# A cross attention of 128 keys with 16 heads of 16: scores in both directions, on 32-row and 32-column parts of TensorE

## What was changed

The keys are written once for all tiles as two copies, one of the even and one of the odd heads (`kx2`), with zeros in place of the others, so that 32 rows hold one head's keys and its neighbour's zeros. The scores are computed twice. The first pass (`queries_keys`) has queries as rows and serves only for the maxima; it is 8 matmuls of 32 rows. The maxima are turned, and the second pass (`keys_queries`) has keys as rows; 16 matmuls of 32 rows are each followed by one that adds the negative maximum, so the exponential needs no bias, covers four heads in one instruction and needs no turn. The values, with a column of ones for the sums, are multiplied into 32-column parts (`values5`), and the result is turned once. GpSimd no longer spreads keys nor rounds weights: ScalarE and VectorE round them, and GpSimd adds the outputs to `x`. The loop goes by single tiles and is written out. `wkv` arrives turned from the host, queries are computed turned, and the addition of `bp` waits for the quantised `x`.

```diff
+            pool.wait_ge(sem("x4_added"), NT + 1)
+            nc.gpsimd.memset(vpad[:].rearrange("p t h d -> p (t h d)"), 0.0).then_inc(sem("prep5_pool"), 1)
+            nc.gpsimd.memset(n4[:].rearrange("p u n -> p (u n)"), 0.0).then_inc(sem("prep5_pool"), 1)
+            pool.wait_ge(sem("prep5_pool"), 1)
+            nc.gpsimd.memset(vpad[:, :, :, 16:17], 1.0).then_inc(sem("prep5_pool"), 1)
+            pool.wait_ge(sem("scale5_ready"), 1)
+            nc.gpsimd.tensor_tensor(sdiag[:], cst["ident"].unsqueeze(1).to_broadcast([P, NT, P]),
+                                    xsc[:, 1, :].unsqueeze(2).to_broadcast([P, NT, P]), ALU.mult).then_inc(sem("prep5_pool"), 1)
             pool.wait_ge(sem("w5_loaded"), 112)
-            pool.wait_ge(sem("xn_ready"), 5 * NT)
-            nc.gpsimd.tensor_tensor(x[:], x[:], bp5[:].unsqueeze(1).to_broadcast([P, NT, D]), ALU.add).then_inc(sem("x_biased"), 1)
-            pool.sem_inc(sem("s5_psum"), 8)
-            pool.wait_ge(sem("prep5_ready"), 6)
...
-            def spread_keys(i, u):
-                for c in range(DC):
-                    pool.wait_ge(sem("s5_psum"), i * 8 + (4 * u + 4))
-                    nc.gpsimd.tensor_tensor(kx[:, u, c], k5T[:, c, bass.ds(i * 2 + u, 1), :].to_broadcast([P, 8, P]),
-                                            cst["head16"].unsqueeze(2).to_broadcast([P, 8, P]), ALU.mult).then_inc(sem("kx_ready"), 1)
...
-
-            for i in range(NT // 2):
-                for u in range(2):
-                    spread_keys(i, u)
-                if i == 0:
-                    pool.wait_ge(sem("w6_scale"), 1)
-                if i < 3:
-                    ternary(i, 2 * i)
+            pool.wait_ge(sem("xi_ready"), 1)
+            nc.gpsimd.tensor_tensor(x[:], x[:], bp5[:].unsqueeze(1).to_broadcast([P, NT, D]), ALU.add).then_inc(sem("prep5_pool"), 1)
+            pool.wait_ge(sem("prep5_pool"), 5)
+            for t in range(NT):
+                pool.wait_ge(sem("ot_ready"), t + 1)
+                nc.gpsimd.tensor_tensor(x[:, t, :], x[:, t, :], ot[:, t % 2, :], ALU.add).then_inc(sem("x5_added"), 1)
...
-                nc.scalar.copy(wkvT[:, k, :], bank[k][:]).then_inc(sem("prep5_ready"), 1)
-            deviation(5)
...
+                for par in range(2):
+                    nc.scalar.activation(kx2[:, c, 4 * half:4 * half + 4, par, :], bank[k][:].rearrange("p (t s) -> p t s", t=4), ACT.Identity,
+                                         bias=bkm[:, c, par:par + 1], scale=cst["parity"][:, par:par + 1]).then_inc(sem("prep5_act"), 1)
...
+            def most_turned(p):
+                act.wait_ge(sem("nT_psum"), p + 1)
+                nc.scalar.copy(n4s[:, p % 2, :], bank[0][:, 0:P]).then_inc(sem("nT_ready"), 1)
+
+            def exps5(p):
+                if p >= 2:
+                    act.wait_ge(sem("pv5_psum"), p - 1)
+                for r in range(4):
+                    act.wait_ge(sem("sT5_psum"), 4 * p + r + 1)
+                    nc.scalar.activation(pT5[:, p % 2, r].rearrange("p j s -> p (j s)"), bank[4 + r][:], ACT.Exp).then_inc(sem("exp5_ready"), 1)
+
+            def sums_out(p):
+                act.wait_ge(sem("pv5_psum"), p + 1)
+                nc.scalar.copy(oTs[:, p % 2, :], bank[4][:]).then_inc(sem("oTs_ready"), 1)
+
+            def outputs5(p):
+                act.wait_ge(sem("oiT_psum"), p + 1)
+                nc.scalar.copy(oiT[:, p % 2].rearrange("p c s -> p (c s)"), bank[5][:, 0:P].bitcast(BF16)).then_inc(sem("oiT_ready"), 1)
+
+            for p in range(NT):
+                most_turned(p)
+                exps5(p)
+                sums_out(p)
+                if p >= 1:
+                    outputs5(p - 1)
+                if p in (0, 1):
+                    magnitudes(p + 1)
+                if 3 <= p < 6:
+                    ternary_rounded(p - 3)
...
+            def project_head(p):
+                dve.wait_ge(sem("o_psum"), p + 1)
+                heads = bank[1][:].rearrange("p (h d) -> p h d", h=H4)
+                then(nc.vector.reciprocal(i5[:, p % 2, :].unsqueeze(2), heads[:, :, 16:17]))
+                nc.vector.tensor_tensor(o5[:, p % 2, :].rearrange("p (h d) -> p h d", h=H4), heads[:, :, 0:16],
+                                        i5[:, p % 2, :].unsqueeze(2).to_broadcast([P, H4, 16]), ALU.mult).then_inc(sem("o5_read"), 1)
...
+                half, c = k // 2, k % 2
+                dve.wait_ge(sem("prep5_act"), half + 11)
+                dve.wait_ge(sem("prep5_psum"), k + 9)
+                nc.vector.tensor_tensor(q5r[:, 2 * k:2 * k + 2, :].rearrange("p t s -> p (t s)"), bank[(2, 3, 6, 7)[k]][:],
+                                        sx5[:, 4 * half:4 * half + 4, :].rearrange("p t s -> p (t s)"), ALU.mult).then_inc(sem("q5r_ready"), 1)
...
+            def most(p):
+                for r in range(4):
+                    dve.wait_ge(sem("s5_psum"), 4 * p + r + 1)
+                    if r == 0 and p >= 2:
+                        dve.wait_ge(sem("nT_ready"), p - 1)
+                    nc.vector.tensor_reduce(n4[:, p % 2, 32 * r:32 * r + 4], bank[r][:].rearrange("p (h n) -> p h n", h=4), AX.X, ALU.max,
                                             negate=True).then_inc(sem("n5_ready"), 1)
-                    if j == 2:
-                        if before is not None:
-                            project(before, 1)
-                        slot_values(i, 1)
-                    if j == 7 and before is not None:
-                        add_outputs5(before)
-                    if j % 2:
-                        copy_p5T_even(i, j - 1)
-                project(i, 0)
-
-            pair5(0, None)
-            with dve.Fori(0, NT // 2 - 1) as i:
-                pair5(i + 1, i)
-            project(NT // 2 - 1, 1)
...
+            def add_output5(p):
+                dve.wait_ge(sem("out5_psum"), p + 1)
+                if p >= 2:
+                    dve.wait_ge(sem("x5_added"), p - 1)
+                nc.vector.scalar_tensor_tensor(ot[:, p % 2, :], bank[3][:, 0:D], osc[:, p, 1:2], ewb[:], ALU.mult, ALU.mult).then_inc(sem("ot_ready"), 1)
+
+            def ternary(w):
+                dve.wait_ge(sem("w6_rounded"), w + 1)
+                then(nc.vector.tensor_scalar(fi[:, w, :], fw[:, w, :], -ROUND, 1.0, ALU.add, ALU.min))
+                nc.vector.tensor_scalar(fi[:, w, :], fi[:, w, :], -1.0, None, ALU.max).then_inc(sem("w6_ternary"), 1)
+
+            dve.wait_ge(sem("prep5_pool"), 2)
+            dve.wait_ge(sem("prep5_act"), 10)
+            for p in range(NT + 2):
+                if p < NT:
+                    most(p)
+                if p >= 2:
+                    add_output5(p - 2)
+                if 1 <= p <= NT:
+                    project_head(p - 1)
+                    project_rest(p - 1)
+                if p == 2:
+                    dve.wait_ge(sem("w6_psum"), 1)
+                    then(nc.vector.tensor_scalar(fws[:, 2, :], bank[2][:, 0:3], 1.0 / (1024 * D), EPS, ALU.mult, ALU.add))
+                    nc.vector.reciprocal(fws[:, 3, :], fws[:, 2, :]).then_inc(sem("w6_scale"), 1)
+                if 4 <= p < 7:
+                    ternary(p - 4)
...
+            def queries_keys(p):
+                pe.wait_ge(sem("prep5_act"), 14 if p < 4 else 16)
+                if p == 0:
+                    pe.wait_ge(sem("q5r_ready"), 4)
+                    pe.wait_ge(sem("v5_ready"), 4)
+                if p >= 1:
+                    pe.wait_ge(sem("n5_ready"), 4 * p)
+                    pe.wait_ge(sem("nT_ready"), p)
+                if p >= 2:
+                    pe.wait_ge(sem("o5_read"), p - 1)
+                if p >= 3:
+                    pe.wait_ge(sem("ot_ready"), p - 2)
                 for c in range(DC):
+                    for r in range(4):
+                        rows = slice(32 * r, 32 * r + 32)
+                        last = nc.tensor.matmul(bank[r][:, D * c:D * c + D], q5T[rows, c, p, :], kx2[rows, c, p].rearrange("p a s -> p (a s)"), start=True, stop=True)
+                        if c == DC - 1:
+                            last.then_inc(sem("s5_psum"), 1)
+
+            def turn_most(p):
+                pe.wait_ge(sem("n5_ready"), 4 * p + 4)
+                nc.tensor.transpose(bank[0][:, 0:P], n4[:, p % 2, :], ident).then_inc(sem("nT_psum"), 1)
+
+            def keys_queries(p):
+                pe.wait_ge(sem("nT_ready"), p + 1)
+                if p >= 1:
+                    pe.wait_ge(sem("oTs_ready"), p)
+                if p >= 2:
+                    pe.wait_ge(sem("oiT_ready"), p - 1)
+                for j in range(4):
+                    c, par = j // 2, j % 2
+                    for r in range(4):
+                        rows = slice(32 * r, 32 * r + 32)
+                        nc.tensor.matmul(bank[4 + r][:, P * j:P * j + P], kx2[rows, c, p, par, :], q5T[rows, c, p, :], start=True, stop=False)
+                    for r in range(4):
+                        rows = slice(32 * r, 32 * r + 32)
```

(192 more changed lines are left out.)

159 lines of the change are left out of this document (34 added, 125 removed).

## What the kernel has to compute

```
q = _qdq(x) @ _qdq(wq).T + bq
kv = cond @ wkv.T + bkv
k, v = jnp.split(kv, 2, axis=-1)
q = q.reshape(B, N, H, Dh)                 # H = 16 heads, Dh = 16
k = k.reshape(B, M, H, Dh)
v = v.reshape(B, M, H, Dh)
attn = jax.nn.softmax(jnp.einsum('bnhd,bmhd->bhnm', q, k) * scale, axis=-1)
o = jnp.einsum('bhnm,bmhd->bnhd', attn, v).reshape(B, N, C)
out = _qdq(o) @ _qdq(wp).T + bp
```

## The kernel as it stood

| what | value |
|---|---|
| time, median of 3 runs | 884.95 us (883.24 to 885.09) |
| span of the profiled execution | 896.7 us |
| PE busy | 671.8 us (75%) |
| DVE busy | 527.2 us (59%) |
| ACT busy | 344.6 us (38%) |
| POOL busy | 317.1 us (35%) |
| last addition of the fourth stage starts | 644.69 us |
| first copy of the fifth stage's loop starts | 681.09 us |
| last scaling of the fifth stage's outputs starts | 823.98 us |

### One profiled run, no edit

The page is one execution under the profiler, slowest core; times in us unless marked ns, Lnnn a source line. Parts: engine busy times, 40 slices in busy tenths (PEclk is TensorE's granted clock), DMA queues, the critical chain, the costliest instruction groups (busy, mean ns, idle before and its releaser), DMA issues.

```text
span 896.7 us, 12741 instructions
## 1 busy us (share of the span) xinstructions
PE 671.8 (75%) x3876; PEld 471.4 (53%) x3878; DVE 527.2 (59%) x1035; ACT 344.6 (38%) x967; POOL 317.1 (35%) x271
## 2 busy tenths in 40 slices
PE   4729895341999999955799999998867574977465
PEld 3327442330788888954535555566545353555233
DVE  4885999664455555515314434355587858467785
ACT  2403301422333333322335455466445241544544
POOL 2450587554000000024078465471156928110000
PEclk9959998555999999985599999999989766687787
DMA  9740002556411111144000000000120000000000
GB/s 332 261 141 0 1 0 94 168 176 209 107 48 47 47 47 47 37 121 144 1 0 1 1 0 0 0 0 1 52 89 0 1 0 1 0 0 0 0 18 29
DMA packets 35713, 49.81 MB, mean 56 GB/s; under 512 B 3032, under 2 KB 26784, under 8 KB 35424
## 3 DMA queue, kind: packets, MB, share of 16 engines
q1 hardware_dynamic: 33152, 41.26, 14.5%
q0 software_dynamic: 2528, 8.13, 2.5%
HBM read 38.37 MB, written 11.01 MB: 55 GB/s over the span
## 4 chain that ended last, share of the span: by engine, by line
PE 60%; DVE 20%; ACT 8%; issue 5%; POOL 3%; DMA 2%; another core or an unknown queue 1%; SPq 0%; DVEq 0%; ACTq 0%; POOLq 0%
PE bank L1500 13%; PE bank L1513 4%; PE bank L1617 4%; PE bank L1616 3%; PE bank L1671 3%; PE bank L1803 3%; POOL sorted_rows L469 3%; PE bank L1638 2%; PE bank L1821 2%; ACT sm L689 2%; PE bank L1388 2%; DVE qk L902 2%; PE bank L1431 2%; PE bank L1432 2%; ACT s5m L773 2%
## 5 line engine op out<-in xcount | busy, mean ns | idle before, releaser
L644 ACT ACTIVATE hf<-bank,be 128x256 f32<-128x256 f32 x120 | 50.5, 472 | 86.3 <-PE bank L1500 72.3
L1500 PE MATMUL bank<-h,wsp 128*128 128x256 f16 x720 | 81.3, 273 | 2.1 <-DVE h L1054 1.4
L475 POOL DMA_INDIRECT yg<-expert_rows,pos x16 | 15.6, 975 | 185.7 <-DMA expert_rows<-yb 181.1
L1500 PEld LDWEIGHTS bank<-h,wsp 128*128 x720 | 69.6, 98 | 12.0 <-issue 3.8
L773 ACT ACTIVATE s5m<-bank,n 128x128 f32<-128x128 f32 x128 | 45.4, 370 | 75.4 <-DVE n L1252 75.3
L1052 DVE CAST h<-hf 128x512 f16<-128x512 f32 x60 | 25.6, 427 | 65.1 <-ACT hf L644 63.6
L1803 PE MATMUL bank<-kx,q5s 128*128 128x512 f32 x64 | 43.7, 784 | 21.7 <-DVE q5s L1247 21.7
L457 POOL TENSOR_TENSOR kvp<-xnT,cxT 128x512 f32<-128x512 f32 x32 | 34.8, 1110 | 47.6 <-DVE xnT L881 39.6
L1157 DVE SCALAR_TENSOR_TENSOR sm<-bank,const 128x512 f32<-128x512 f32 x32 | 22.1, 691 | 50.1 <-PE bank L1638 50.1
L485 POOL TENSOR_TENSOR rq<-qs,const 128x256 f32<-128x256 f32 x32 | 23.2, 726 | 78.3 <-ACT qs L695 78.2
L559 ACT CAST wsp<-wraw 128x2048 f16<-128x2048 f32 x12 | 22.6, 1899 | 73.1 <-DMA wraw<-in_L_ffn_W 73.1
(11 more groups left out here) (300 smaller groups left out, 1631.1 us busy)
## 6 DMA issues: line engine op xcount, KB each, us to landing
wraw<-in_L_ffn_W SPq DMA_DIRECT2D x16, 512.0 KB, 4.5
wraw<-in_L_ffn_W SPq DMA_DIRECT2D x8, 1024.0 KB, 5.4
sorted_rows<-early POOLq DMA_DIRECT2D x2, 1920.0 KB, 14.0
xg<-sorted_rows SPq DMA_DIRECT2D x15, 256.0 KB, 2.8
expert_rows<-yb SPq DMA_DIRECT2D x15, 256.0 KB, 2.2
tapR<-in_kpad SPq DMA_DIRECT2D x16, 128.0 KB, 6.7
x<-in_x SPq DMA_DIRECT2D x1, 1024.0 KB, 5.9
cx<-in_ctx SPq DMA_DIRECT2D x1, 1024.0 KB, 10.0
```

The source lines that it names most:

```text
L644: last = nc.scalar.activation(hf[:, p, SLOTS * k:SLOTS * k + SLOTS], bank[2 * (layer - 1) + p][:, SLOTS * k:SLOTS * k + SLOTS], ACT.Gelu, ...
L1500: last = nc.tensor.matmul(b[:, SLOTS * (f % 2):SLOTS * (f % 2) + SLOTS], w[a_][:, c, P * f:P * f + P], inp[:, b_, c, :], start=(c == 0 and ...
```

## A guess before measuring

The prediction took the 143 us loop to be bound by waits along fixed orders, no engine being busy over 98.36 us. Gains of 55 us in the loop and 6 in the preparation gave 885 - 61 = 824 us, range 804 to 850.

## Timing with the edit

The kernel now needs 8.4% less time.

| | before | after |
|---|---|---|
| time, median (4 runs each) | 885.02 us (883.24 to 886.83) | 812.56 us (807.41 to 815.32) |
| ratio after to before | | 0.9162 (95% interval 0.9108 to 0.9215) |
| span of the profiled execution | 896.7 us | 813.4 us (its own time 815.32 us) |

The kernel is 72.5 us faster. The two spans differ by 83.3 us, of which 12.0 us lie ahead of the change, where both kernels are alike: that part took 645.0 us in the trace of before and 633.0 us in that of after. So the comparison goes by stretches of the trace, not by the spans.

The account below looks back on a forecast made before the run.

Parts of the forecast that it names:

- Row parts run side by side: Loop's score passes: four 32-row parts overlap as 64-column halves do, so 128 columns cost 0.24 us, a second pass 1.9.
- The prediction's way to slower: Loop: 32-row parts run one after another, 56 matmuls in a row a tile; loop about 180 us, kernel near 915; slower 0.04.
- GpSimd and VectorE hold each other up, and taking the rounding away helps: Loop: VectorE's quantising takes 7.07 us while GpSimd rounds at 7125 ns an instruction, so they share something; no separate gain given.
- A loop of 88 us in place of 143: Loop: 64 us for eight tiles, about 10 for weights, 14 for filling and draining; a gain of 55 us.
- the sum of the parts: One loop tile: second pass 1.9, exponentials 2.4, last values 0.5, copy 0.6, turned maxima 0.3, signalling about 1; together 6.7 us.
- The surcharge to 8 for a low clock: Loop: a tile's 6.7 us taken as 8 because the clock is low at times, so 64 us for eight tiles.
- Weights' magnitudes and rounding: Loop: weight magnitudes and rounding, now on ScalarE and VectorE, add about 10 us.
- Filling and draining: Loop: its filling and draining add 14 us to the eight tiles.
- Six us off the preparation: Preparation of 36 us: addition to x leaves VectorE's 8.47 us burst, wkvT copies go, values' matmuls stand bare; 6 us less.
- After the loop: no change expected: Rest of the kernel after the loop: the prediction gave it no term; its 61 us cover only loop and preparation.

## Afterwards

### Why the prediction was right, and where its sizes were off

The forecast was 824 us with a range of 804 to 850; 812.56 us were measured.

*Row parts run side by side: right.* The prediction expected matmuls that use different 32-row parts of TensorE to run at the same time, as matmuls into 64-column halves do in the fourth stage. In the new kernel four 128-column matmuls on 32-row parts took 0.22 us together, as long as one. Ordered so that neighbours share their rows (and the bank they write), the same matmuls made the kernel take about 877 us instead of 812.6. The prediction's way to slower, 915 us, had all matmuls of a tile one after another at a clock of 0.75; here only the two score passes were put so.

*GpSimd and VectorE hold each other up, and taking the rounding away helps: right.* VectorE's 0.35 us operation ended 0.16 us after GpSimd's 7.09 us one, having lasted 7.07 us. The rounding alone was worth 19 to 20 us (866.1 us without it in the old kernel, 832.2 us with it back on GpSimd in the new), and the spreading of keys 18 us more in the old kernel (848.5 us with GpSimd idle in the loop). The prediction gave neither a price of its own.

*A loop of 88 us in place of 143: too long by 17 us; this is the term that was mis-sized.* It had three parts. A tile was put at 8 us, eight of them 64. Tiles without rounding are 6.64 us apart in the trace of the new kernel (exponentials at 689.56 and 696.20 us), just the 6.7 us that the sum of the parts gave. That agreement is in part luck: the chain of such a tile has 2.07 us of exponentials where 2.4 were taken and 0.69 of values where 0.5 were, and in place of the turned maxima it runs through the copy of the quantised outputs, their projection and the turning of the heads (0.28, 0.39 and 0.44 us). The surcharge to 8 for a low clock was wrong: 0.91 was granted in the loop, and 1.00 in its tiles from 681.5 to 726.7 us, not the 0.75 of before. Weights' magnitudes and rounding were put at 10 us; five tiles with them take 7.6 to 8.1 us, 6.4 us more in all. In the three that round, which take 7.9 us each, the chain runs mostly through VectorE, which is busy for 7.07 of the 8.00 us from 704.2 to 712.2:

```profile
705.19 2.49 DVE n L1221 x4
...
711.35 1.14 DVE fi L1232
...
713.13 2.49 DVE n L1221 x4
```

Filling and draining were put at 14 us beside eight whole tiles; the first exponential starts 8.4 us into the loop (673.83 us), the eighth at 726.67, and the loop ends 9.4 us after that, so beyond the eighth tile's 6.64 us they add 11.2. Together that is 53.1 + 6.4 + 11.2 = 70.7 us.

*Six us off the preparation: 3.6 came (36.0 to 32.4 us).* The addition to `x` left VectorE's burst, which fell from 8.47 to 3.88 us, and an operation on 8 numbers that had taken 2.35 us fell to 0.17. The copies of `wkvT` went too. In return, the clearing of the padded values on GpSimd (3.51 us) now meets VectorE's layer norm, and the values' matmuls stand alone ahead of the loop. The timeline and the chain of the new kernel show both:

```profile
633.43 3.51 POOL L516 MEMSET vpad<- 128x4096 f32 x1 [10.78 <-DVE x L1082]
```
```profile
634.69 2.29 DVE ve L867
...
643.89 3.88 DVE xn L1190 x8
...
656.60 7.96 PE bank L1737 x32
```

VectorE's line 867 works on 8 numbers a partition and ends within 0.1 us of the clearing. The same operation took 0.17 us in the kernel before, where GpSimd was idle at that moment:

```profile
646.34 0.17 DVE L871 TENSOR_SCALAR ve<-mv 128x8 f32<-128x8 f32 x1
```

*After the loop: no change expected; 4.6 us more in the profiled execution.* In the traces of the five variants that were run it took 72.8 to 75.6 us: 73.7 and 73.8 in the two of the old kernel, 72.8, 72.9 and 75.6 in the three of the new. The new kernel's clock was 0.72 there, against 0.76 before. This was not pursued, and is not counted as an effect of the change. The three misses have different signs: 17 us too long in the loop, 2.4 us too short in the preparation and 4.6 us after the loop leave about 10 of the 11 us between 824 and 812.6.

The main cause of the measured 72.5 us is thus double. Half (36.5 us) is GpSimd's work in the loop, as the old kernel with an idle GpSimd shows at 848.5 us: VectorE's short operations no longer last as long as GpSimd's. Of this half the 19 us of the rounding are shown twice, as putting it back on GpSimd in the new kernel cost 19.6 us; the 18 us of the spreads also hold TensorE's wait for them and a higher granted clock of the loop (0.87 for 0.79), which were not separated. The other half (36.0 us, from there to 812.6) is the new computation in a chain that was bound by dependent steps; in it the rounding, which the kernel with the idle GpSimd leaves out, is done again, on ScalarE and VectorE, for 6.4 us of the loop, together with two of the magnitudes. A tile with the idle GpSimd took 12.8 us (a pair of tiles was 25.5 us, from one copy of queries at 714.6 to the next at 740.1) and takes 6.64 us now, or 7.6 to 8.1 us with magnitudes or rounding. This half needs the overlap of row parts: without it the new kernel takes about 877 us, more than the old one with an idle GpSimd. Cutting each long exponential into four cost 12.3 us, about 6 us by the exponentials themselves and most of the rest by a lower clock. What the other steps are worth, such as the missing turns, was only argued.

### What to carry to other kernels

When a short VectorE operation has a median of 0.35 us and a maximum of 7 us, look at what GpSimd ran in the same microseconds; moving GpSimd's long element-wise work to ScalarE and VectorE can pay even where GpSimd looked free (19.6 us here). Contractions over 16 or 32 rows are worth placing on different row parts, and neighbours in the queue should then use different rows and, as here, different banks: the other order cost 65 us. In a chain of dependent steps, count the steps of a tile, and not the engines' busy shares.

### What was not expected of the hardware

The order of matmuls changed the granted clock: with 32-row parts in series it was 0.57 over a loop in which TensorE was busy 89% of the time (132.79 of 148.70 us), and with the parts side by side 0.91 at 68% busy (48.26 of 70.70 us). Over whole executions it was 0.827 to 0.845 in series and 0.875 to 0.893 side by side. A clearing, which reads no tensor, also holds VectorE up: beside the 3.51 us one an operation on 8 numbers took 2.29 us in place of 0.17, and the Trainium skill, SBUF — State Buffer, section Who interferes with whom, has it that a `tensor_scalar` in a two-port mode contends with GpSimd, with which this trace agrees.
